# Attention and feed forward of a transformer layer: two programs with a barrier made one program

**Profiler page.** The page is one execution under the profiler, slowest core; times in us unless marked ns, Lnnn a source line. Parts: engine busy times, 40 slices in busy tenths (PEclk is TensorE's granted clock), DMA queues, the critical chain, the costliest instruction groups (busy, mean ns, idle before and its releaser), DMA issues. The chain is left out here.

```text
span 1425.5 us, 23483 instructions
## 1 busy us (share of the span) xinstructions
PE 1352.2 (95%) x8455; PEld 822.9 (58%) x8455; DVE 1070.8 (75%) x1681; ACT 834.8 (59%) x1492; POOL 169.2 (12%) x153
## 2 busy tenths in 40 slices
PE   4899999999999999999999999984799999999997
PEld 3434444444444444444444444323699999999997
DVE  5778888888988888888888888713556566565665
ACT  2277777777777777777777777760333333333331
POOL 0000000100000001001000010011322222222221
PEclk8699999999999999999999999975799999999999
DMA  6947447366374573773754645001411212112120
GB/s 189 151 96 121 113 122 121 108 150 120 105 150 94 131 135 101 139 127 99 149 117 114 130 96 99 18 15 62 151 46 52 81 44 88 44 55 77 44 88 30
DMA packets 102052, 141.54 MB, mean 99 GB/s; under 512 B 11544, under 2 KB 56104, under 8 KB 101928
## 3 DMA queue, kind: packets, MB, share of 16 engines
q1 hardware_dynamic: 101968, 140.44, 42.9%
HBM read 89.01 MB, written 50.46 MB: 98 GB/s over the span
## 5 line engine op out<-in xcount | busy, mean ns | idle before, releaser
L525 ACT ACTIVATE probs<-ps_exp 128x512 f32<-128x512 f32 x1024 | 562.4, 596 | 186.8 <-PE ps_exp L378 184.5
L640 DVE TENSOR_REDUCE mx<-ps_max 128x2 f32<-128x1024 f32 x512 | 615.6, 1217 | 57.7 <-PE ps_max L407 56.9
L378 PE MATMUL ps_exp<-qs,ks 52*128 52x512 f32 x1024 | 407.3, 465 | 14.3 <-ACT probs L525 12.9
L407 PE MATMUL ps_max<-ks,qs 50*128 50x512 f32 x1024 | 372.2, 458 | 12.2 <-DVE mx L640 7.3
L378 PEld LDWEIGHTS ps_exp<-qs,ks 52*128 52x128 f32 x1024 | 165.4, 185 | 315.0 <-ACT probs L525 274.7
L388 PE MATMUL ps_pv<-probs,vals 128*32 128x512 f32 x2048 | 276.0, 611 | 0.1
L1017 ACT ACTIVATE act_out<-ps,b 128x512 f32<-128x512 f32 x128 | 88.2, 689 | 183.0 <-PE ps L959 182.8
L407 PEld LDWEIGHTS ps_max<-ks,qs 50*128 50x128 f32 x1024 | 148.1, 189 | 21.5 <-DVE mx L640 13.9
L977 PE MATMUL ps<-w_hi,h_hi 128*128 128x256 f32 x512 | 148.1, 289 | 1.2 <-issue 1.1
L1097 DVE CAST h_hi<-act_out 128x512 fp32r<-128x512 f32 x128 | 57.1, 446 | 118.8 <-ACT act_out L1017 118.6
L977 PE MATMUL ps<-w_lo,h_hi 128*128 128x256 f32 x512 | 144.3, 282 | 0.0
(11 more groups left out here) (143 smaller groups left out, 1719.0 us busy)
## 6 DMA issues: line engine op xcount, KB each, us to landing
qs<-q_parts_dram SPq DMA_DIRECT2D x186, 128.0 KB, 5.9
ks<-k_parts_dram SPq DMA_DIRECT2D x186, 128.0 KB, 6.6
q_parts_dram<-q_parts SPq DMA_DIRECT2D x64, 256.0 KB, 2.1
k_parts_dram<-k_parts SPq DMA_DIRECT2D x64, 256.0 KB, 5.3
rows_to_turn<-attn_out SPq DMA_DIRECT2D x18, 512.0 KB, 4.7
xt<-in_inputs_turned SPq DMA_DIRECT2D x16, 512.0 KB, 3.8
x_res<-in_L_attn_inputs SPq DMA_DIRECT2D x16, 512.0 KB, 4.2
attn_out<-normed SPq DMA_DIRECT2D x16, 512.0 KB, 7.4
```

The lines of the kernel that those rows point to most:

```text
L378: nc.tensor.matmul(ps_exp[u % 2][:], ks[e][low:low + ROWS_EXP, c, kt * P:(kt + 1) * P], qs[e][low:low + ROWS_EXP, c, :], start=True, stop= ...
L407: last = nc.tensor.matmul(ps_max[n % 2][:, odd, :], qs[e][low:low + ROWS_MAX, c, qt * P:(qt + 1) * P], ks[e][low:low + ROWS_MAX, c, :], st ...
L525: nc.scalar.activation(probs[:, u % 8, :], ps_exp[u % 2][:], ACT.Exp).then_inc(exp_done, 1)
L640: nc.vector.tensor_reduce(mx[:, c // 4, qt, :].rearrange("p (o c) -> p o c", o=2)[:, :, c % 4:c % 4 + 1], ps_max[n % 2][:], AX_X, ALU.max) ...
```

**Old kernel.**

| | before |
| --- | --- |
| time, median of 3 | 1427.71 us (1423.2 to 1427.73) |
| profiled execution: its time / its span | 1427.32 us / 1425.5 us |
| TensorE matmul busy | 1352.2 us (95%) |
| VectorE busy | 1070.8 us (75%) |
| ScalarE busy | 834.8 us (59%) |
| GpSimd busy | 169.2 us (12%) |
| granted TensorE clock, mean | 0.963 of full |

**Reference program.**

```python
q, k, v = (split_heads(x @ W + b) for W, b in ((Wq, bq), (Wk, bk), (Wv, bv)))
scores = einsum('bhqd,bhkd->bhqk', q, k) / sqrt(16) + bias[None]
ctx = einsum('bhqk,bhkd->bhqd', softmax(scores), v)
y = layernorm(x + ctx @ Wo + bo)                       # 16 x 512 x 256

probs = softmax(y @ Wr.T)                              # 8 experts
h = gelu(y @ W1[7] + b1[7])                            # hidden 1024
out = layernorm(y + (h @ W2[7] + b2[7]) * probs[:, 7:8])
```

**Change tried.** The feed forward is moved into attention's block, and the barrier between them is gone. Attention's slots end with slot 15. The feed forward's tensors lie over attention's that are free by then. In slot 14 the weights are loaded, in slot 15 the first rows. In slot 15 VectorE splits the weights, TensorE turns the router's weights and the rows of batch 0 through ps_side, and the first four of the eight pieces of batch 0's first product are computed between the exponentials' scores (at u = 47, 51, 55, 59). What slots 16 and 17 did (context transposes "ct" and "cb", output projection "wo", layer norm) is put between the pieces of the first two feed-forward slots (table ASIDE); batch 0's first product uses four PSUM banks there. The slots after those two are as before. The second weight split (w2_lo) goes from GpSimd to VectorE, that of w1_hi from ScalarE to VectorE.

```diff
+        (3, "wr", 0), (35, "yt", 0), (43, "yt", 1))
...
-FIRST, LAST = -1, BATCH + 2
+FIRST, LAST = -1, BATCH - 1
...
+PRODUCTS_AT = {47: 0, 51: 1, 55: 2, 59: 3}
+ASIDE = {(-1, 3): ("wo", 0, BATCH), (-1, 4): ("wo", 1, BATCH), (-1, 5): ("ct", 0, BATCH), (-1, 6): ("ct", 1, BATCH),
+         (-1, 7): ("ct", 2, BATCH), (0, 0): ("ct", 3, BATCH), (0, 1): ("cb", 0, BATCH), (0, 2): ("cb", 1, BATCH),
+         (0, 4): ("wo", 0, BATCH + 1), (0, 5): ("wo", 1, BATCH + 1)}
+
+READ_BEHIND = {(-1, 3): (-1, -1), (-1, 4): (-1, 2), (-1, 5): (-1, 3), (-1, 6): (-1, 5)}
+SPLIT_WEIGHTS_AT = {26: 0, 28: 1, 37: 2, 41: 3}
...
         @block.sync
+                if s == BATCH - 2:
+
+                    sync.dma_start(w1_raw[:], w1_view).then_inc(w1_in, 16)
+                    sync.dma_start(w2_raw[:], w2_view).then_inc(w2_in, 16)
...
+                if s == BATCH - 1:
+                    sync.wait_ge(y_saved, 16 * (s - 3))
+                    sync.wait_ge(xt_low, 2 * BATCH)
+                    sync.dma_start(y_turn[0][:], y_view[0]).then_inc(y_turn_in[0], 16)
...
         @block.tensor
+                    if s == LAST and u in PRODUCTS_AT:
+                        first_product(0, PRODUCTS_AT[u])
...
+            probs_times_values(BATCH - 1, (BATCH - 1) % 2, 15)
+
+            def f_slot(s, e, has_n, has_f):
+                begin = isinstance(s, int) and s < 0
+                if has_n and not begin:
+                    turn_rows(s + 1, e, 0)
+                    turn_rows(s + 1, e, 1)
+                if has_f:
+                    second_product(s, e, 0)
+                    second_product(s, e, 1)
+                for i in range(HC):
+                    if has_n and not (begin and i < 4):
+                        first_product(s + 1, i)
+                        if i % 2 == 0 and not begin:
+                            router(s + 1, i // 2)
+                    if has_f:
+                        for half in SECOND_BEHIND[i]:
+                            second_product(s, e, half)
+                    for kind, j, at in asides(s, i):
+                        fill(kind, j, at)
+                if begin:
+                    for t in range(TILES):
+                        router(0, t)
...
         @block.vector
+                if begin:
+                    normalise(0, BATCH - 3)
+                    normalise(1, BATCH - 3)
+                    dve.wait_ge(exp_full, BATCH * STEPS)
+                if first:
+                    dve.wait_ge(pv_done, BATCH * 16)
...
+                for kind, j, at in reads_behind(s, -1):
+                    read(kind, j, at, 0)
```

More of the change, by code:

```diff
@@ L67, in uses_of @@
 def uses_of(s):
-    return [(u, kind, i) for u, kind, i in USES if within(s, *PRESENT[(kind, i) if kind == "nm" else kind])]
+    if s >= BATCH:
+        return [(0, kind, i) for kind, i, at in ASIDE.values() if at == s]
+    return [(u, kind, i) for u, kind, i in sorted(USES) if within(s, *PRESENT[(kind, i) if kind == "nm" else kind])]
 def used(s, kind, i):
@@ new lines, in layers @@
+        h_lo = [over("h_lo0", [P, HC, SEQ], "ks1", F32R), over("h_lo1", [P, HC, SEQ], "q_parts", F32R)]
+        act_out = over("act_out", [P, 4, SEQ], "vals0")
+        f_out = over("f_out", [P, 2, TILES, DIM], "vals1")
+        f_res, f_normed = f_out[:, 0], f_out[:, 1]
+        yt_hi, yt_lo = xt_hi, xt_lo
+        y_turn = [over("rows_to_turn0", [P, TILES, DIM], "xt"), sb("rows_to_turn1", [P, TILES, DIM])]
+        y_res = [sb(f"residual_rows{i}", [P, TILES, DIM]) for i in range(2)]
+        ffn = sb("ffn", [P, TILES, DIM])
@@ new lines, in layers @@
+        wr_raw = sb("wr_raw", [EXPERTS, DIM])
+        wr = sb("wr", [P, CH, 2, EXPERTS], F32R)
+        b1_raw = sb("b1_raw", [HC, P])
+        b1 = sb("b1", [P, HC])
+        b2 = sb("b2", [P, DIM])
+        top = sb("top", [P, TILES])
+        logits = sb("logits", [P, TILES, EXPERTS])
+        shifted = sb("shifted", [P, TILES, EXPERTS])
+        expd = sb("expd", [P, TILES, EXPERTS])
+        total = sb("total", [P, TILES])
+        f_inv = sb("f_inv", [P, TILES])
+        gate = [sb(f"gate{i}", [P, TILES]) for i in range(2)]
@@ new lines, in layers @@
+        f_stats = sb("f_stats", [P, TILES, 6])
+        f_moments = sb("f_moments", [P, TILES, 2])
+        f_rstd = sb("f_rstd", [P, TILES])
+        ps_t = ps_exp
+        ps_r = ps_pv[:, 0:TILES * 2 * EXPERTS].rearrange("p (t k x) -> p t k x", t=TILES, k=2)
+        ps_1 = [ps_max[0][:, i, :] for i in range(2)]
+        ps_2 = [ps_max[1][:, i, :].rearrange("p (a d) -> p a d", a=2) for i in range(2)]
+        ps_begin = ps_1 + [ps_max[1][:, i, :] for i in range(2)]
+        f_const_in = sem("f_const_in")
@@ new lines, in layers @@
+        b2_in = sem("b2_in")
+        w1_in = sem("w1_in")
+        yt_high = sem("yt_high")
+        w2_in = sem("w2_in")
+        wr_high = sem("wr_high")
+        w1_high = sem("w1_high")
+        w1_low = sem("w1_low")
+        w2_high = sem("w2_high")
+        w2_low = sem("w2_low")
+        y_turn_in = [sem(f"y_turn_in{i}") for i in range(2)]
+        y_res_in = [sem(f"y_res_in{i}") for i in range(2)]
+        t_full = sem("t_full")
+        t_high = sem("t_high")
+        t_read = sem("t_read")
@@ new lines, in layers @@
+        r_full = sem("r_full")
+        r_step = sem("r_step")
+        r_exp = sem("r_exp")
+        f1_full = sem("f1_full")
+        f1_act = sem("f1_act")
+        h_high = sem("h_high")
+        h_low = [sem(f"h_low{i}") for i in range(2)]
+        f2_full = sem("f2_full")
+        f2_read = sem("f2_read")
+        gated = sem("gated")
+        f_ln_stats = sem("f_ln_stats")
+        f_ln_moments = sem("f_ln_moments")
+        f_pool_through = sem("f_pool_through")
+        f_dve_through = sem("f_dve_through")
@@ L228, in slots, with f_slots, asides, reads_behind @@
                 slot(s, s % 2)
+        def f_slots(eng, f_slot):
+            f_slot(-1, 1, True, False)
+            f_slot(0, 0, True, True)
+            with eng.Fori(0, (BATCH - 2) // 2) as pair:
+                f_slot(Linear(pair, 2, 1), 1, True, True)
+                f_slot(Linear(pair, 2, 2), 0, True, True)
+            f_slot(BATCH - 1, 1, False, True)
+        def asides(s, i):
+            return [ASIDE[(s, i)]] if isinstance(s, int) and (s, i) in ASIDE else []
+        def reads_behind(s, i):
+            if not isinstance(s, int):
+                return []
+            return [use for at, use in ASIDE.items() if READ_BEHIND.get(at, at) == (s, i)]
         def has_a(s):
@@ L354, in _, with f_store @@
             slots(sync, slot)
-            sync.wait_ge(y_saved, BATCH * 16)
+            def f_slot(s, e, has_n, has_f):
+                if isinstance(s, int) and s < 0:
+                    return
+                if has_n:
+                    if not (isinstance(s, int) and s == 0):
+                        sync.wait_ge(gated, count(s * TILES))
+                        sync.dma_start(y_res[1 - e][:], y_view[count(s + 1)]).then_inc(y_res_in[1 - e], 16)
+                    sync.wait_ge(t_full, count(s * CH + CH))
+                    sync.dma_start(y_turn[1 - e][:], y_view[count(s + 3) % BATCH]).then_inc(y_turn_in[1 - e], 16)
+                if isinstance(s, int) and s == 0:
+                    keep(BATCH - 2)
+                    keep(BATCH - 1)
+                    sync.wait_ge(y_saved, BATCH * 16)
+                else:
+                    f_store(s - 1)
+            sync.wait_ge(side_full, used(BATCH - 1, "yt", 1))
+            sync.dma_start(y_turn[0][:], y_view[2]).then_inc(y_turn_in[0], 16)
+            sync.wait_ge(side_read, used(BATCH, "wo", 1))
+            sync.dma_start(x_res[:], x_view[BATCH - 1]).then_inc(xres_in, 16)
+            keep(BATCH - 3)
+            def f_store(w):
+                sync.wait_ge(f_ln_done, count(w + 1))
+                sync.dma_start(out_view[count(w)], f_normed[:]).then_inc(out_saved, 16)
+            f_slots(sync, f_slot)
+            f_store(BATCH - 1)
+            sync.wait_ge(out_saved, BATCH * 16)
         @block.tensor
@@ L508, in slot, with turn_rows @@
                         second_projection(*SECOND_AT[u])
+                    if s == LAST and u in PRODUCTS_AT:
+                        first_product(0, PRODUCTS_AT[u])
+            def turn_rows(n, e, c):
+                if c == 0:
+                    pe.wait_ge(y_turn_in[1 - e], count(n * 8 + (16 - 8 * (1 - e))))
+                wait(pe, t_read, n * 2 + c - 3)
+                for t in range(TILES):
+                    last = nc.tensor.transpose(ps_t[c][:, t * P:(t + 1) * P], y_turn[1 - e][:, t, c * P:(c + 1) * P], ident[:])
+                last.then_inc(t_full, 1)
@@ new lines, in router @@
+            def router(n, t):
+                if t == 0:
+                    if isinstance(n, int) and n == 0:
+                        pe.wait_ge(ctx_kept, BATCH * GROUPS)
+                    else:
+                        pe.wait_ge(t_read, count(n * 2))
+                    wait(pe, r_step, n * 6 - 5)
```

(142 more changed lines are left out.)

436 lines of the change are left out of this document (116 added, 320 removed).

**Predicted.** TensorE's program order was taken to bound both halves, a chain of latencies the seam; 51.7 + 3 us saved, less 4, 1, 6 and 3 put back, about 41 us: 1427.7 - 41 = 1387 us, range 1377 to 1400.

**Outcome.** The kernel now needs 3.3% less time.

| | before | after |
| --- | --- | --- |
| time, median of 4 | 1425.95 us (1423.2 to 1427.73) | 1377.71 us (1377.46 to 1379.85) |
| profiled execution: its time / its span | 1427.32 / 1425.5 us | 1379.85 / 1378.1 us |
| TensorE matmul busy | 1352.2 us (95%) | 1333.7 us (97%) |
| VectorE busy | 1070.8 us (75%) | 1073.9 us (78%) |
| granted TensorE clock, mean | 0.963 | 0.985 |

The ratio is 0.9667, with a 95% interval from 0.9645 to 0.9689: 48.2 us less by the medians, 47.4 us by the two spans. All times here are of fast executions; one of the ten of the kernel before with matmuls thrown away (further down) was slow, 1684.9 us at a mean clock of 0.70, and is left out of its interval.

A forecast was written before the change was run, and what follows sets the result against it.

The forecast's parts named there:

- The stretch of 51.7 us from the last products with the values to the first matmul of the feed forward goes off the path: At the seam, layer-norm tail, barrier, loads and weight splits run serially from 957.12 to 1008.78 us; removing them saves 51.7 us.
- The four pieces of batch 0's first product cost 4 us in slot 15 and the clock gives back 3: In slot 15, 4 of the pieces' 5.7 us are not hidden in idle; a clock held high saves an estimated 3 us.
- 14 us from slot 15 to the first second product, where before some 13 us went by from the feed forward's first matmul at 1008.78 us: Behind slot 15, table load, Gelus, splits and attention's reads take 14 us against some 13 before: 1 us put back.
- What is left of attention's transposes and projections costs TensorE 6 us in slot 0 of the feed forward, and 2 to 3 us of waits on the one PSUM bank they go through: In feed-forward slot 0, leftover transposes and projections cost TensorE about 6 us, and side-bank waits 2 to 3 us.
- The steady slots are unchanged: The steady slots were forecast to stay as before, with no term in the sum.
- Stalls between the in-order engines and on the weights' loads could have made it slower: In slots 14, 15 and the two mixed slots, stalls lose over 55 us, giving about 1435 us; chance of slower 0.02.

**Why the prediction was right in its mechanism and too small in size.**

The forecast was 1387 us, in a range of 1377 to 1400; measured were 1377.7 us, 0.7 us inside the range's lower end, which is less than the kernels vary from execution to execution: that it lies inside is in part luck. It gave 41 us of gain, and 48 came.

The main cause: at the seam between attention and feed forward the kernel ran a chain of waits with one thing at a time, and the change puts it beside TensorE's work. The seam is what lay between attention's last products with the values and the feed forward's first second product: what was left of attention's transposes, projections and layer norms, the barrier, the loads, the weight splits and the first product of batch 0. TensorE's first matmul of batch 0's second product started at 1025.82 us before and at 973.99 us after, 51.8 us sooner, and 4.4 us of that were given back in the next slot. Undoing the parts one by one shows where it lay. With the leftover of attention done ahead of the feed forward the changed kernel took 1397.6 us, +19.9. With batch 0's first four pieces behind slot 15 it took 1385.0 us, +7.3, and with the weights also loaded late 1392.4 us, +7.5 more. With all of that in series, but in one program and with the first rows early, it took 1415.5 us. What then still parts it from the kernel before is 9.6 us by the medians, 10.8 us in the traces. About 5 us of it lie between the end of attention's last layer norm and the feed forward's first matmul: 2.0 us up to the issue of the weights' load (barrier, start of the second program, other loads ahead of it), 1.2 us in the load, and 1.8 us between the load and the first matmul, where before the split began on ScalarE and batch 0's rows were split behind it. The rest lies elsewhere, 2.7 us of it ahead of that layer norm. The change also moved that step to VectorE; no run moved it alone.

The strongest rival was TensorE's clock: before, it was granted 0.50 (1.2 GHz) from 950 to 1010 us, and after the change 1.00 (2.4 GHz). It was not the main cause. The kernel before, with matmuls thrown away in slot 15 and behind each leftover product, held 1.00 until past 980 us and took 1421.1 against 1426.4 us: 5 of 48 us, or 8 in single traces. The low clock that was left behind 985 us comes on top of it, an estimate of 3 us from the lengths and distances of the matmuls there. The low clock comes with the chain: in the changed kernel with the leftover done ahead, TensorE was busy 5.19 and 5.67 us of ten from 970 to 990 and the clock fell to 0.78 and 0.53. The Trainium skill, in "TensorE: Matmul & The Clock Gate", section "What's actually happening", says that a gate sets the clock by how busy the engine has been; these windows agree.

Point by point:

- *The stretch of 51.7 us from the last products with the values to the first matmul of the feed forward goes off the path.* Right. It held two kinds of time, idle and half-speed work. The longest times without a matmul were 11.3 us (the last layer norm and its store, barrier, start, first loads), 2.3 us for the rows and 6.0 us for the splits of weights and rows.
- *The four pieces of batch 0's first product cost 4 us in slot 15 and the clock gives back 3.* Near in sum: the last products with the values start 0.85 us later than before, against 1 us forecast; but from ScalarE's last row of maxima in slot 15 to there it was 35.3 us before and 34.7 after, so the slot itself came out 0.6 us shorter. Neither of the two terms was measured alone.
- *14 us from slot 15 to the first second product, where before some 13 us went by from the feed forward's first matmul at 1008.78 us.* Both were too short: 16.0 us and 17.0 us. The second was an estimate and not read from the trace: the eight pieces and the router's matmuls took 14.9 us (1008.78 to 1023.64), the turned rows and a wait of 1.1 us behind them the rest. As the difference of the two decides, the step was mis-sized by 2 us, and the change gained them.
- *What is left of attention's transposes and projections costs TensorE 6 us in slot 0 of the feed forward, and 2 to 3 us of waits on the one PSUM bank they go through.* This step failed most, by 4.6 us of the 6 to 7 that were missing. From the first matmul of the second product to the turning of batch 2's rows it took 24.5 us before and 28.9 us after: 4.4 us, not 9. Three groups of four transposes at 0.44 us each, and two projections of 12 matmuls that start 0.12 us apart, are 1.3 + 2.8 = 4.1 us of work; the price was taken too high, and waits hardly came, as each read of the bank had one or more pieces of other work between it and the next fill.
- *The steady slots are unchanged.* Right: from batch 2's turned rows to the end it is 375.1 us before and 375.2 after (1425.5 - 1050.36 and 1378.1 - 1002.91).
- *Stalls between the in-order engines and on the weights' loads could have made it slower*, by 55 us to about 1435: nothing of the kind (and 55 us above the forecast would be 1442). TensorE's longest wait between 957 and 1004 us was 1.0 us, and the loads of the weights in slot 14 left the last row of maxima in slot 15 1.5 us later than before (923.3 against 921.8). In the four traces without these loads it lay at 921.0 to 921.8 us, in the four with them at 921.4 to 923.3 and, in one long execution, at 932.3, so a cost of about 1 us is not ruled out.

**What to carry to other kernels.**

Where two stages follow each other, list what the seam does in series: the tail of the first, the barrier, the loads, the preparation of the second. Each can lie beside the main engine's work if its memory and its banks are free in time; here the tail alone was 20 of 48 us, and one program with everything still in series gained about 10, of which the barrier can have had only a part. Taking away the barrier alone would have been at most a fifth of the gain. Price the work that is moved between other matmuls by start-to-start distances at full clock, and add waits only where two steps through the same bank stand next to each other. And look up the second stage's own first stretch in the trace before subtracting it.

**What the runs showed of the hardware.**

- The clock fell inside slot 15 although TensorE looked busy: in the changed kernel with the pieces behind slot 15 it was busy 8.13 us of ten from 940 to 950, and the clock went to 0.94 and then 0.50. With the pieces inside slot 15 the same window shows 10.00 and it stayed at 1.00. Matmuls whose result is thrown away, in the same places, held it too, and from slot 15's last row of maxima to the end that kernel was 3.6 us shorter in the one trace of each, though it issued 24 matmuls more. A second, short fall stays open: from 970 to 980 us TensorE was busy 9.43 us in the kernel with the pieces behind, and its clock was 0.50 from 980 to 982; in the changed kernel it was busy 8.86 us, and the clock stayed at 1.00.
- Prices of parts undone one by one added up by the medians (1412.4 us and 3 us for the store, against 1415.5 us measured) and within about 2 us in the traces, which need not be so where parts hide each other.
